# Attention with a quantised side branch: a second home for turned sums, a new order of output tiles, and quantisation's last pass moved

## The diff under test

- The turned sums of odd groups from 9 on go to a second tile, made of the two buffers that held turned probabilities of groups 0 to 7; a transfer or copy into a home waits for the output product two tiles back instead of one.
- The lists place the output products f and w of tiles 10 to 13 closer together and between groups, and the sum transfers pd earlier among the probabilities' transposes td. The first output tiles start before group 6's sums.
- Quantisation's third pass (subtract the rounding constant, multiply by the scale) leaves GpSimd: ScalarE subtracts (qa), and VectorE multiplies and adds in one instruction (qd).
- The first output product waits for each of weff's eight blocks singly instead of for all.
- After each of the first three weight products (m0.0 to m0.2), TensorE multiplies zeros four times into a bank that is not in use.
- The last tile's order is f15.0 pt15 f15.1 w15.0 w15.1.

```diff
 TENSOR_ORDER
...
-x10.3 s11.5 x10.4 x10.5 w9.0 w9.1 q32 q33 q34 q35 q36 q37 q38 q39 f10.0 s12.0 s12.1 x11.0 s12.2
-s12.3 x11.1 s12.4 x11.2 x11.3 s12.5 x11.4 s12.6 x11.5 w10.0 s13.0 s13.1 x12.0 s13.2 s13.3 x12.1
-s13.4 x12.2 x12.3 s13.5 x12.4 s13.6 x12.5 x12.6 f10.1 w10.1 s14.0 s14.1 f11.0 s14.2 w11.0 x13.0
-s14.3 x13.1 s14.4 x13.2 x13.3 s14.5 x13.4 s14.6 s14.7 x13.5 x13.6 f11.1 w11.1 s15.0 s15.1 f12.0
-s15.2 w12.0 x14.0 s15.3 x14.1 s15.4 x14.2 x14.3 s15.5 x14.4 s15.6 s15.7 x14.5 x14.6 x14.7 f12.1
-w12.1 f13.0 f13.1 w13.0 w13.1 f14.0 f14.1 x15.0 x15.1 w14.0 w14.1 x15.2 x15.3 x15.4 x15.5 x15.6
-x15.7 f15.0 pt15 w15.0 f15.1 w15.1
...
+s11.5 x10.4 x10.5 w9.0 f9.1 w9.1 q32 q33 q34 q35 q36 q37 q38 q39 x11.0 s12.0 s12.1 x11.1 s12.2 s12.3
+x11.2 s12.4 x11.3 s12.5 x11.4 s12.6 x11.5 s13.0 s13.1 f10.0 w10.0 s13.2 x12.0 s13.3 x12.1 s13.4
+x12.2 x12.3 s13.5 x12.4 s13.6 x12.5 x12.6 f10.1 w10.1 f11.0 w11.0 f11.1 w11.1 s14.0 s14.1 x13.0
+s14.2 s14.3 x13.1 s14.4 x13.2 x13.3 s14.5 x13.4 s14.6 s14.7 x13.5 x13.6 f12.0 w12.0 f12.1 w12.1
+s15.0 s15.1 x14.0 s15.2 s15.3 x14.1 s15.4 x14.2 x14.3 s15.5 x14.4 s15.6 s15.7 x14.5 x14.6 x14.7
+f13.0 w13.0 f13.1 w13.1 f14.0 f14.1 x15.0 x15.1 w14.0 w14.1 x15.2 x15.3 x15.4 x15.5 x15.6 x15.7
+f15.0 pt15 f15.1 w15.0 w15.1
...
 SYNC_ORDER
...
-td10.3 td10.4 xd24 td10.5 xd25 xd26 xd27 xd28 xd29 xd30 xd31 td11.0 td11.1 td11.2 td11.3 pd10 td11.4
-td11.5 td12.0 td12.1 td12.2 td12.3 td12.4 td12.5 td12.6 td13.0 td13.1 td13.2 td13.3 td13.4 pd11
-td13.5 td13.6 td14.0 td14.1 td14.2 td14.3 td14.4 td14.5 td14.6 td14.7 pd12 td15.0 td15.1 td15.2
-td15.3 td15.4 td15.5 td15.6 td15.7 pd13 pd14
+td10.3 td10.4 xd24 td10.5 xd25 xd26 xd27 xd28 xd29 xd30 xd31 td11.0 td11.1 pd10 td11.2 td11.3 td11.4
+td11.5 td12.0 pd11 td12.1 td12.2 td12.3 td12.4 td12.5 td12.6 td13.0 td13.1 td13.2 td13.3 td13.4 pd12
+td13.5 td13.6 td14.0 td14.1 td14.2 td14.3 pd13 td14.4 td14.5 td14.6 td14.7 td15.0 td15.1 td15.2
+td15.3 td15.4 pd14 td15.5 td15.6 td15.7
...
     def pxt(f):
-        return pxt_early[:, f * C:(f + 1) * C] if f < 8 else pxt_last[:, :]
+        if f < 8:
+            return pxt_early[:, f * C:(f + 1) * C]
+
+        return ptb_both[:, :] if f % 2 else pxt_last[:, :]
...
+                if i == 0 and j < 3:
+
+                    t.wait_ge(v_ab, NCH)
+                    for _ in range(4):
+                        t.matmul(bank[7][:, :], ptb[0][:, 0:128], ptb[0][:, :], start=True, stop=True)
...
             elif kind == "f":
-                if i == 0 and j == 0:
-                    t.wait_ge(v_q, NCH)
                 out_bank(j)
                 for cc in range(NCH):
+                    if i == 0 and j == 0:
+                        t.wait_ge(v_q, cc + 1)
...
+            elif kind == "qa":
+                s.wait_ge(g_q2, i + 1)
+                if i == 0:
+                    s.wait_ge(v_eps, 2)
+                s.activation(out=wk32[i], in_=wk32[i], func=AF.Identity,
+                             bias=unmagic[:, 0:1]).then_inc(a_qz, 1)
...
             elif kind == "qd":
-                v.wait_ge(g_q3, i + 1)
+                v.wait_ge(a_qz, i + 1)
                 if i == 0:
                     v.wait_ge(a_ab, NCH)
-                v.tensor_tensor(out=weff[:, i * C:(i + 1) * C], in0=wk32[i],
-                                in1=weff[:, i * C:(i + 1) * C], op=ALU.add).then_inc(v_q, 1)
+                v.scalar_tensor_tensor(out=weff[:, i * C:(i + 1) * C], in0=wk32[i],
+                                       scalar=scol[:, 0:1], in1=weff[:, i * C:(i + 1) * C],
+                                       op0=ALU.mult, op1=ALU.add).then_inc(v_q, 1)
...
             elif kind == "pd":
...
-                if i >= 9:
-                    y.wait_ge(t_w[1], i)
+                if i >= 10:
+                    y.wait_ge(t_w[1], i - 1)
...
-            g.wait_ge(g_q2, i + 1)
-            g.tensor_scalar(out=wk32[i], in0=wk32[i], scalar1=-MAGIC, scalar2=scol[:, 0:1],
-                            op0=ALU.add, op1=ALU.mult).then_inc(g_q3, 1)
```

More of the change, by code:

```diff
@@ L90 @@
 q17 q18 xt12 q19 xt13 q20 pt2 q21 q22 xt14 q23 xt15 t3.0 s4.0 s4.1 t3.1 x3.0 s4.2 gm0 x3.1 s5.0 s5.1
[L91 to L94, removed]
+pt3 t4.0 s5.2 t4.1 x4.0 t4.2 x4.1 x4.2 s6.0 s6.1 t5.0 s6.2 t5.1 x5.0 t5.2 x5.1 x5.2 s6.3 s7.0 s7.1
@@ L95 @@
+f0.0 w0.0 f0.1 w0.1 f1.0 w1.0 f1.1 w1.1 f2.0 w2.0 f2.1 w2.1 t6.0 s7.2 f3.0 w3.0 f3.1 w3.1 f4.0 w4.0
+f4.1 w4.1 t6.1 x6.0 t6.2 x6.1 s7.3 t6.3 x6.2 x6.3 f5.0 w5.0 f5.1 w5.1 t7.0 f6.0 t7.1 x7.0 t7.2 x7.1
+t7.3 x7.2 x7.3 w6.0 f6.1 w6.1 q24 q25 q26 q27 q28 q29 q30 q31 f7.0 s8.0 s8.1 w7.0 s8.2 s8.3 f7.1
 s8.4 s9.0 s9.1 w7.1 f8.0 s9.2 x8.0 s9.3 x8.1 s9.4 x8.2 x8.3 x8.4 s10.0 s10.1 f8.1 s10.2 x9.0 s10.3
-x9.1 s10.4 x9.2 x9.3 s10.5 x9.4 w8.0 w8.1 s11.0 s11.1 f9.0 f9.1 x10.0 x10.1 s11.2 s11.3 x10.2 s11.4
@@ L103 @@
-x15.7 f15.0 pt15 w15.0 f15.1 w15.1
+x9.1 s10.4 x9.2 x9.3 s10.5 x9.4 w8.0 w8.1 s11.0 s11.1 f9.0 x10.0 x10.1 x10.2 s11.2 s11.3 x10.3 s11.4
+s11.5 x10.4 x10.5 w9.0 f9.1 w9.1 q32 q33 q34 q35 q36 q37 q38 q39 x11.0 s12.0 s12.1 x11.1 s12.2 s12.3
+x11.2 s12.4 x11.3 s12.5 x11.4 s12.6 x11.5 s13.0 s13.1 f10.0 w10.0 s13.2 x12.0 s13.3 x12.1 s13.4
+x12.2 x12.3 s13.5 x12.4 s13.6 x12.5 x12.6 f10.1 w10.1 f11.0 w11.0 f11.1 w11.1 s14.0 s14.1 x13.0
+s14.2 s14.3 x13.1 s14.4 x13.2 x13.3 s14.5 x13.4 s14.6 s14.7 x13.5 x13.6 f12.0 w12.0 f12.1 w12.1
@@ L110 @@
 t2.0 px1 e3.1 t2.1 al3 q16 ln6 px2 q17 q18 xt12 q19 xt13 ln7 q20 q21 q22 xt14 q23 xt15 t3.0 ln8 e4.0
[L111 to L117, removed]
+t3.1 e4.1 e4.2 px3 al4 e5.0 qa0 t4.0 qa1 t4.1 e5.1 t4.2 e5.2 qa2 px4 al5 qa3 e6.0 qa4 t5.0 t5.1 qa5
+t5.2 e6.1 qa6 e6.2 px5 qa7 al6 e6.3 e7.0 e7.1 ln9 t6.0 e7.2 t6.1 t6.2 ln10 t6.3 e7.3 al7 px6 t7.0
+t7.1 t7.2 t7.3 px7 ln11 q24 q25 q26 q27 q28 q29 q30 q31 e8.0 e8.1 e8.2 e8.3 e8.4 al8 e9.0 e9.1 e9.2
+e9.3 e9.4 ln12 al9 px8 e10.0 e10.1 ln13 e10.2 e10.3 e10.4 ln14 e10.5 px9 al10 ln15 e11.0 e11.1 e11.2
+e11.3 e11.4 e11.5 al11 px10 q32 q33 q34 q35 q36 q37 q38 q39 e12.0 e12.1 e12.2 e12.3 e12.4 e12.5
+e12.6 al12 px11 e13.0 e13.1 e13.2 e13.3 e13.4 e13.5 e13.6 al13 px12 e14.0 e14.1 e14.2 e14.3 e14.4
+e14.5 e14.6 e14.7 al14 px13 e15.0 e15.1 e15.2 e15.3 e15.4 e15.5 e15.6 e15.7 al15 px14 px15
 """
@@ L124 @@
 mx3.1 pt0 al3 st6.1 pt1 dg3 lt3 nm12 st7.0 sc3 st7.1 sc4 pt2 nm14 sc5 st8.0 sc6 st8.1 sc7 mx4.0 gs0
[L125 to L128, removed]
+mx4.1 ga0 mx4.2 al4 mx5.0 dg4 lt4 pt3 mx5.1 qd0 mx5.2 qd1 al5 qd2 mx6.0 dg5 qd3 lt5 qd4 mx6.1 qd5
+mx6.2 qd6 mx6.3 al6 mx7.0 qd7 dg6 lt6 mx7.1 nm16 nm17 w0.0 w0.1 st9.0 w1.0 w1.1 st9.1 w2.0 w2.1 nm18
+nm19 mx7.2 w3.0 st10.0 w3.1 st10.1 w4.0 w4.1 nm20 mx7.3 nm21 al7 dg7 lt7 w5.0 w5.1 st11.0 st11.1
+w6.0 nm22 nm23 w6.1 mx8.0 mx8.1 w7.0 mx8.2 mx8.3 mx8.4 al8 ap8.0 lt8 ap8.1 mx9.0 ap8.2 mx9.1 ap8.3
 w7.1 ap8.4 mx9.2 mx9.3 st12.0 mx9.4 st12.1 al9 st13.0 ap9.0 lt9 ap9.1 mx10.0 ap9.2 nm24 ap9.3 mx10.1
@@ L131 @@
 w8.0 ap10.1 w8.1 ap10.2 nm29 ap10.3 nm30 ap10.4 nm31 ap10.5 lt10 mx11.0 mx11.1 mx11.2 mx11.3 mx11.4
-mx11.5 al11 ap11.0 lt11 ap11.1 ap11.2 w9.0 ap11.3 ap11.4 w9.1 ap11.5 mx12.0 mx12.1 mx12.2 mx12.3
-mx12.4 mx12.5 mx12.6 al12 ap12.0 lt12 ap12.1 w10.0 ap12.2 ap12.3 mx13.0 ap12.4 ap12.5 mx13.1 ap12.6
+mx11.5 al11 ap11.0 lt11 ap11.1 ap11.2 w9.0 ap11.3 ap11.4 ap11.5 w9.1 mx12.0 mx12.1 mx12.2 mx12.3
+mx12.4 mx12.5 mx12.6 al12 ap12.0 lt12 ap12.1 mx13.0 ap12.2 ap12.3 mx13.1 ap12.4 ap12.5 ap12.6 w10.0
 mx13.2 mx13.3 mx13.4 mx13.5 mx13.6 al13 ap13.0 lt13 ap13.1 ap13.2 ap13.3 ap13.4 ap13.5 w10.1 ap13.6
[L135 to L138, removed]
+w11.0 w11.1 mx14.0 mx14.1 mx14.2 mx14.3 mx14.4 mx14.5 mx14.6 mx14.7 al14 ap14.0 lt14 ap14.1 ap14.2
+ap14.3 ap14.4 ap14.5 ap14.6 ap14.7 w12.0 w12.1 mx15.0 mx15.1 mx15.2 mx15.3 mx15.4 mx15.5 mx15.6
+mx15.7 al15 ap15.0 lt15 ap15.1 ap15.2 ap15.3 ap15.4 ap15.5 ap15.6 ap15.7 w13.0 w13.1 w14.0 w14.1
+pt15 w15.0 w15.1
 """
@@ L142 @@
 ld0 ld1 ld2 ld3 ld4 ld5 ld6 ld7 ld8 ld9 ld10 ld11 ld12 ld13 ld14 ld15 ld16 ld17 pd4 pd5 ld18 xd16
-ld19 xd17 ld20 xd18 ld21 xd19 pd6 xd20 ld22 xd21 ld23 pd7 xd22 xd23 td8.0 td8.1 td8.2 ld24 ld25
+ld19 xd17 ld20 xd18 ld21 xd19 xd20 ld22 xd21 ld23 pd6 pd7 xd22 xd23 td8.0 td8.1 td8.2 ld24 ld25
 td8.3 ld26 td8.4 ld27 td9.0 pd8 td9.1 td9.2 ld28 td9.3 td9.4 ld29 ld30 ld31 pd9 td10.0 td10.1 td10.2
-td10.3 td10.4 xd24 td10.5 xd25 xd26 xd27 xd28 xd29 xd30 xd31 td11.0 td11.1 td11.2 td11.3 pd10 td11.4
-td11.5 td12.0 td12.1 td12.2 td12.3 td12.4 td12.5 td12.6 td13.0 td13.1 td13.2 td13.3 td13.4 pd11
-td13.5 td13.6 td14.0 td14.1 td14.2 td14.3 td14.4 td14.5 td14.6 td14.7 pd12 td15.0 td15.1 td15.2
-td15.3 td15.4 td15.5 td15.6 td15.7 pd13 pd14
+td10.3 td10.4 xd24 td10.5 xd25 xd26 xd27 xd28 xd29 xd30 xd31 td11.0 td11.1 pd10 td11.2 td11.3 td11.4
+td11.5 td12.0 pd11 td12.1 td12.2 td12.3 td12.4 td12.5 td12.6 td13.0 td13.1 td13.2 td13.3 td13.4 pd12
+td13.5 td13.6 td14.0 td14.1 td14.2 td14.3 pd13 td14.4 td14.5 td14.6 td14.7 td15.0 td15.1 td15.2
+td15.3 td15.4 pd14 td15.5 td15.6 td15.7
 """
@@ L195, in build_nc @@
     qT = sb("qT", [128, NCH * 512], BF16)
-    ptb = [sb(f"ptb{i}", [128, 512], BF16) for i in range(2)]
```

(10 more changed lines are left out.)

## The program it belongs to

```python
xn = _layernorm(x)                                  # x: (4, 4096, 1024) f32
q, k, v = xn @ Wq.T, xn @ Wk.T, xn @ Wv.T           # 1024 x 1024 weights
attn = softmax(where(causal, q @ k.T / 32, -inf))
scale = max(abs(kernel)) / 7
w = clip(round(kernel / scale), -8, 7) * scale      # simulated int4
y = xn @ w + bias + (xn @ a) @ b                    # a: 1024 x 16, b: 16 x 1024
return x + attn @ v + y
```

## Where the time went without the edit

| | |
|---|---|
| time, median of three runs | 495.14 us (494.8 to 495.26) |
| the profiled execution | 494.64 us, span of its slowest core 493.1 us |
| TensorE products | 459.5 us busy, 93% |
| VectorE, ScalarE, GpSimd | 211.8, 147.8, 100.3 us busy |
| granted TensorE clock, in tenths, last eight of 40 slices | 9 9 9 9 7 8 9 9 |
| chain that ended last, largest shares | TensorE 71%, DMA 7%, SyncE's queue 7%, GpSimd 7% |

### Its profile

One profiled execution on the slowest core, in us unless ns is written; L12 is line 12 of the kernel. 1 busy time (PEld: TensorE's weight loads), 2 busy tenths in 40 slices (PEclk: granted clock), 3 DMA queues, 4 the chain that ended last, 5 costly groups with the idle time before them and its releaser, 6 DMA issues.

```text
span 493.1 us, 7575 instructions; the slowest of 8 cores (488.9 to 493.1 us)
## 1 busy us (share of the span) xinstructions
PE 459.5 (93%) x2362; PEld 221.4 (45%) x2362; DVE 211.8 (43%) x431; ACT 147.8 (30%) x326; POOL 100.3 (20%) x86
## 2 busy tenths in 40 slices
PE   5799999999989989999999999999999996993996
PEld 1235865555434434444444444444443442441442
DVE  5429978677774323213485913024132141130111
ACT  4444787555330021133233123222212221111001
POOL 0001221128962343400200202000002020002220
PEclk9999999999999999999999999999999997997899
DMA  7994799901108959530586598202116042026311
GB/s 194 335 319 194 225 311 264 252 20 21 24 2 188 279 109 242 163 85 2 155 208 186 107 200 149 54 1 34 38 39 143 1 118 70 1 43 149 100 51 43
DMA packets 68838, 63.11 MB, mean 128 GB/s; under 512 B 57376, under 2 KB 57504, under 8 KB 68032
## 3 DMA queue, kind: packets, MB, share of 16 engines
q1 hardware_dynamic: 63904, 44.22, 35.6%
q0 software_dynamic: 4896, 18.42, 12.8%
HBM read 42.76 MB, written 8.39 MB: 104 GB/s over the span
## 4 chain that ended last, share of the span: by engine, by line
PE 71%; DMA 7%; SPq 7%; POOL 7%; issue 3%; DVE 2%; ACT 1%; DVEq 0%; POOLq 0%; ACTq 0%
PE bank L507 19%; PE bank L470 18%; PE bank L539 11%; PE bank L457 11%; PE bank L531 9%; DMA xnT<-wqk 4%; SPq L825 4%; DMA pxt<-pxn 3%; POOL xn L878 3%; SPq L780 2%; POOL xn L875 2%; POOL xn L881 2%; PE bank L372 2%; PE bank L429 1%; DVE weff L772 1%
## 5 line engine op out<-in xcount | busy, mean ns | idle before, releaser
L470 PE MATMUL bank<-xnT,qT 128*128 128x512 bf16 (+1 forms) x528 | 116.8, 369 | 0.7 <-ACT qT L587 0.4
L686 DVE TENSOR_REDUCE negm<-bank 128x1 f32<-128x512 f32 (+1 forms) x72 | 47.4, 660 | 127.9 <-PE bank L470 110.7
L507 PE MATMUL bank<-xn,xs 128*128 128x512 bf16 x400 | 93.0, 383 | 0.0
L597 ACT ACTIVATE pr<-bank,negm 128x512 bf16<-128x512 f32 (+1 forms) x72 | 48.0, 666 | 146.0 <-DVE negm L686 145.7
L470 PEld LDWEIGHTS bank<-xnT,qT 128*128 128x128 bf16 x528 | 51.4, 98 | 58.4 <-issue 1.3
L531 PE MATMUL bank<-weff,xnT 128*128 128x512 bf16 x256 | 60.0, 379 | 1.2 <-DVE weff L772 1.2
L507 PEld LDWEIGHTS bank<-xn,xs 128*128 128x128 bf16 x400 | 39.6, 99 | 47.4 <-issue 2.2
L888 POOL DMA_DIRECT2D out<-xr x15 | 8.8, 584 | 245.6 <-DVE xr L736 240.1
L457 PE MATMUL bank<-xnT,m_sb 128*128 128x512 bf16 (+1 forms) x320 | 57.9, 336 | 0.2 <-issue 0.2
L736 DVE TENSOR_TENSOR xr<-bank,xr 128x512 f32<-128x512 f32 x32 | 22.0, 691 | 84.0 <-PE bank L539 68.8
L539 PE MATMUL bank<-wv_sb,pxt 128*128 128x512 bf16 x128 | 33.9, 419 | 15.0 <-DMA pxt<-pxn 14.0
(11 more groups left out here) (78 smaller groups left out, 361.6 us busy)
## 6 DMA issues: line engine op xcount, KB each, us to landing
xnT<-xall SPq DMA_DIRECT2D x18, 512.0 KB, 7.1
xr<-xown POOLq DMA_DIRECT2D x16, 512.0 KB, 4.8
out<-xr POOLq DMA_DIRECT2D x15, 512.0 KB, 4.0
xs<-xall SPq DMA_DIRECT2D x14, 512.0 KB, 6.3
xn<-wqk SPq DMA_DIRECT2D x8, 512.0 KB, 11.0
xnT<-wqk SPq DMA_DIRECT2D x8, 512.0 KB, 18.0
xn<-wker SPq DMA_DIRECT2D x4, 1024.0 KB, 14.9
wv_sb<-wvT POOLq DMA_DIRECT2D x2, 1024.0 KB, 17.2
```

The lines of the kernel that those rows point to most:

```text
L470: mm = t.matmul(ps_s[n % 2][:, 0:w], q_of(p)[:, cc * 512 + (p % 4) * 128:cc * 512 + (p % 4 + 1) * 128], tokens_T[:, b, cc, 0:w], start=(cc ...
L507: mm = t.matmul(ps_px[h][:, :], prob[:, k * 128:(k + 1) * 128], xn[:, L * C + h * 512:L * C + (h + 1) * 512], start=(L == 0), stop=(last a ...
L597: s.activation(out=pr[n % 8][:, 0:w], in_=ps_s[n % 2][:, 0:w], func=AF.Exp, bias=negm[p % 2][:, b:b + 1], scale=1.0, accum_out=lsum[p % 2] ...
L686: v.reduce_max(negm[p % 2][:, b:b + 1], ps_s[n % 2][:, 0:w], axis=AX.X, negate=True).then_inc(v_mx, 1)
```

## Forecast, written ahead of the run

The prediction took TensorE as the bound, busy 459.5 of 493.1 us, so only its idle time and slow products could be won: 495.1 - 19.9 - 1.0 + 1 = about 475 us, range 471 to 481.

## On the chip

Faster: a run takes 4.6% less time than it did.

The kernel after the change took 472.6 us (median of four runs, 471.5 to 474.8), beside 495.2 us before: a ratio of 0.954 (95% interval 0.949 to 0.959), 22.6 us less. The prediction was 475 us with a range of 471 to 481. The profiled execution took 471.5 us, with a span of 469.9 us on its slowest core. Times, ratios and ranges here leave out the few executions, of 549 to 571 us, in which cores of one die ran at a lower granted clock.

What follows compares the result with a forecast made beforehand.

Steps and rivals of the forecast that it cites:

- The main cause: Late output products waiting for turned sums: all three waits, 14.0 us, and 5.9 us of slow products go, 19.9 us in all.
- The way to end slower: Output products taken from between scores leave three groups waiting 8.1 us each for probabilities' transfers: about 504 us; slower, chance 0.03.
- The queue behind which they stood: Late sum transfers queue behind the next group's probability transposes, their only destination being taken; 14.0 us of waits, longest 8.1 us.
- The new places of the output products: Late in the kernel, output products come some ten products after their sums, helping remove all three waits, 14.0 us.
- the 1.0 us at the end: At the kernel's end, the last turned copy hides behind the second output half, saving 1.0 us.
- The slow products: After two late waits, products take 3.57, 2.97 and 6.26 us; these go with the waits, saving 5.9 us.
- The early half: Quantisation loses a GpSimd pass; weights come some 9 us earlier, but TensorE waits only 1.2 us for them: counted 0.
- 1 us back for new waits: An allowance for small new waits, no place named: 1 us added to the forecast time.
- The reason given for counting 0: In quantisation, the new ScalarE pass sits between exponentials and can delay them by as much as is won: 0.
- The zero products: Among the first weight products, they fill idle stretches between arriving weight pieces: 0.

## Looking back

### Why the prediction was right

**The main cause.** Of the 22.6 us, about 20 come from the transfers of turned sums 11 to 13 starting earlier, so that TensorE neither stands waiting for them nor runs slowly afterwards. Put into the old kernel alone, the second home and the new order of the DMA queue took it from 495.2 to 475.4 us, 19.8 us less, where the prediction had 19.9 us for it. In the trace of the kernel before, three output products stand 1.17, 4.71 and 8.12 us until their transferred sum lands (timeline of TensorE; in brackets the wait):

```profile
375.81 1.89 PE L539 MATMUL bank<-wv_sb,pxt 128*128 128x512 bf16 x8 [1.17 <-DMA pxt<-pxn]
...
412.74 3.57 PE L539 MATMUL bank<-wv_sb,pxt 128*128 128x512 bf16 x8 [4.71 <-DMA pxt<-pxn]
...
454.27 6.26 PE L539 MATMUL bank<-wv_sb,pxt 128*128 128x512 bf16 x16 [8.12 <-DMA pxt<-pxn]
```

In the trace of the kernel after, none does. The way to end slower that the prediction named, waits for the probabilities' own transfers, did not come: the trace after has none of these either.

**The queue behind which they stood.** The prediction held that each transfer was late because it stood in SyncE's list behind the next group's probability transposes, and that it stood there because its only home was taken until the output product before. In the kernel before, the place in the list is what held them. SyncE's timeline shows the transfers for w12.0 and w13 leave 0.15 us after the transposes ahead of them, and that for w11.0 does the same at 371.33 us, so none of the three had still to wait for its home:

```profile
372.84 34.61 SPq L825 DMA_TRANSPOSE xs<-pr  x10
407.60 1.22 SPq L817 DMA_TRANSPOSE pxt<-pxn  x1
437.51 11.24 SPq L825 DMA_TRANSPOSE xs<-pr  x8
448.90 12.94 SPq L817 DMA_TRANSPOSE pxt<-pxn  x2
```

The home limits how far forward they can go. With the transfers alone moved ahead, and still one home, the kernel took 486.0 us, 0.986 of the time before: the waits before w11 and w12 went, but 5.11 us before w13 stayed, and the queue stood 63.0 us waiting for output products to free the home, which brought small new waits. With a second home as well it took 475.4 us. The place in the queue alone gives about 7 us of 20, and the two together the rest; the second home with the old queue order was not measured.

**The new places of the output products.** The prediction said that the transfers' order and the home, and also the output products' places some ten products behind their sums, would remove the waits. The new places bring no distance: in the list of TensorE w11.0, w12.0 and w13.0 stand 20, 23 and 22 steps behind the last step of their sum, and stood 22, 26 and 25 behind it before. Nor were they needed. With the places alone the kernel took 509.5 us, as its waits rose to 26.7 us, and with the home and the transfers' order alone the waits were gone. What the new TensorE order does give late in the kernel is the 1.0 us at the end: the second half's product with weff runs while the last turned sum is copied, and that wait is missing from the trace after. The times are too close to show it: 474.6 us with the home, the transfers' order and the new places from group 8 on, 475.4 us without the places.

**The slow products.** The prediction counted 5.9 us of slow products as a result of the idle time: twice eight products in 3.57 and 2.97 us instead of 1.73, and sixteen in 6.26 us instead of 3.45. In the windows of the kernel before (us; busy us and count of TensorE, its weight loads, VectorE, ScalarE, GpSimd; granted clock, DMA share, GB/s) the clock is low just there:

```profile
378.00:404.00 26.00, 26.00 (x127) 12.22 (x126) 7.92 (x20) 3.89 (x12) 1.40 (x2) 1.00 0.14 30
404.00:418.00 14.00, 9.29 (x32) 3.62 (x31) 2.08 (x3) 3.43 (x8) 2.07 (x2) 0.78 0.44 112
418.00:446.00 28.00, 28.00 (x130) 12.52 (x127) 6.99 (x18) 4.09 (x11) 1.81 (x2) 0.99 0.14 34
446.00:462.00 16.00, 7.88 (x25) 3.04 (x25) 1.38 (x2) 1.27 (x2) 1.65 (x3) 0.68 0.41 92
```

The granted clock is 1.00 and 0.99 in the stretches in which TensorE is busy throughout, and 0.78 and 0.68 in those with the two longer waits. Eight products in 3.57 us after a wait are at the level of 1.2 GHz, eight in 1.73 us at that of 2.4 GHz. That idle time is the cause was shown with the waits left in. With spare products run through them, sixteen products after the longest wait took 3.61 us on the four cores where 0.95 to 1.91 us of idle time were left, and 5.05 to 6.13 us on the four where 2.06 to 3.88 us were left, while the transfers ran on all eight. The Trainium skill, on the page "TensorE: Matmul & The Clock Gate", section "HAM oscillation — how this bites in real kernels", says that a wait for a DMA between bursts of products can send the clock down, so that the next burst starts slowly; the trace agrees with 4.71 us of waiting before eight products in 3.57 us.

**The early half, the term that was mis-sized.** The early half is what the change does ahead of group 8: quantisation's pass, the single waits for weff and the earlier first output tiles. The prediction counted nothing for quantisation and gave 1 us back for new waits. The traces show idle time fall there from 4.17 to 1.88 us, 2.3 us won, and the eight cores take 157.9 us before and 155.1 us after, by the median, from the first query products to those of groups 8 to 11. So 475 was some 2 to 3 us high. The weights did come some 9 us earlier, as predicted: GpSimd's last pass ended at 141.9 us before and at 131.7 us after. The reason given for counting 0, that the new ScalarE pass can hold up the exponentials by as much as is won, was right for one wait and missed another. In ScalarE's timeline of the kernel after, the pass stands before the exponential that TensorE needs:

```profile
131.78 1.15 ACT L625 ACTIVATE xn<-xn,unmagic 128x1024 f32<-128x1024 f32 x1 [0.36 <-POOL xn L896]
132.84 0.28 ACT L613 ACTIVATE alpha<-negm,negmf 128x4 bf16<-128x4 f32 x1
133.03 0.45 ACT L607 ACTIVATE pr<-bank,negm 128x256 bf16<-128x256 f32 x1
```

TensorE's score product at 133.72 us waited 1.42 us for that exponential, against 0.27 us of such waiting before: 1.15 us more, as much as TensorE no longer waits for weff. A wait of 0.46 us for the diagonal matrix with which probabilities are turned (diag) is new too. But the order of the early half also puts output products between turned probabilities that stood side by side before, and so 2.75 us of waiting for their copies (0.88 and 1.87 us) went. The prediction's rows did not hold these waits. That it is this order which removed them was not tested alone, and the times of the slowest core can't resolve the early half: with only what the change does from group 8 on, the kernel took 474.6 us, with an interval that overlaps the whole change's.

**The zero products.** The prediction counted them as 0, since they fill idle stretches between arriving weight pieces. Without them the changed kernel took 470.6 us in its own comparison, a ratio of 0.951 to the kernel before against 0.954 with them, in overlapping intervals. In its trace TensorE waits 3.6 us for weight pieces; with the zero products it waits for none, and yet the first query products start no earlier, at 45.2 us by the median over the eight cores either way and at 45.0 us in the kernel before. That start varies by core between 44.1 and 46.9 us, more than the two times differ.

### What to carry to other kernels

A wait for a DMA is first a question of where the transfer stands in its issuing engine's list and whether its destination is free; here a second buffer, taken from one that had become idle, and a new order of the list were worth 20 us without touching a product. Count a long TensorE wait with the slow products behind it: 14.0 us of waits cost 19.9 us. An operation that waits for a transfer is not helped by a place closer to its inputs: the new product order alone cost 14 us.

### What the runs showed that was not expected

The transfer's landing time differs by core, and with it the time of the products after it. When 34 spare products were put ahead of w13 in the kernel before, the transfer landed 5.5 us after its issue on one core and 8.1 us on another. That left 1.02 and 3.88 us of idle time, and the cores' spans were 486.2 and 492.8 us, of which about 1 us was there before the waits; the eight cores of the kernel before lie between 488.9 and 493.1 us. Filling a wait with spare products is thus a weak remedy: it gave 2.8 us by its ratio of 0.994 to the kernel before, against 19.5 us by the ratio of 0.961 for earlier transfers.
